# Order of the loads and stores between the shared expert and the routed experts

## The diff under test

On SyncE, the second part of wdn and the store of the third group of output rows move ahead of the wait for the scatter; the load of lo[0] moves ahead of the first part of wdn. The waits move with the transfers that they guard. LATE are the column bounds of the parts: 2176 KB, 1536 KB and 512 KB; what lies behind LATE[2] (1152 KB) is loaded earlier.

```diff
             out_init(0)
             out_init(1)
+            sp.wait_ge(sgu_done, FIC * (NG - 1))
+            sp.dma_start(wdn[:, LATE[0]:LATE[1]], d["wdn"][:, LATE[0]:LATE[1]]).then_inc(wdn_in, 16)
+            out_init(2)
             sp.wait_ge(scattered, 16 * 2 * NT)
             for b in range(2):
                 xs_load(b, b)
-            sp.dma_start(wdn[:, 0:LATE[0]], d["wdn"][:, 0:LATE[0]]).then_inc(wdn_in, 16)
-            sp.wait_ge(sgu_done, FIC * (NG - 1))
-            sp.dma_start(wdn[:, LATE[0]:LATE[1]], d["wdn"][:, LATE[0]:LATE[1]]).then_inc(wdn_in, 16)
-            out_init(2)
             sp.wait_ge(slots_ok, 2)
             sp.wait_ge(init_in, 16 * (NG - 1))
             low_load(0, 0)
+            sp.dma_start(wdn[:, 0:LATE[0]], d["wdn"][:, 0:LATE[0]]).then_inc(wdn_in, 16)
             sp.wait_ge(sgu_done, FIC * NG)
             sp.dma_start(wdn[:, LATE[1]:LATE[2]], d["wdn"][:, LATE[1]:LATE[2]]).then_inc(wdn_in, 16)
             low_load(1, 1)
```

## What the kernel has to compute

```python
def _expert(h, g, u, d):
    return jnp.einsum('...i,hi->...h', jax.nn.silu(h @ g.T) * (h @ u.T), d)
shared_out = _expert(x, sg, su, sd)            # H = 256, I = 704
logits = x @ wr.T + rb
probs = jax.nn.softmax(logits, axis=-1)
scores, idx = jax.lax.top_k(probs, TOP_K)      # 2 of 7
scores = scores / scores.sum(axis=-1, keepdims=True)
w = jnp.sum(scores[..., None] * jax.nn.one_hot(idx, E_ROUTED, dtype=x.dtype), axis=-2)
out = shared_out
for e in range(E_ROUTED):
    out = out + w[..., e:e + 1] * _expert(x, rg[e], ru[e], rd[e])
...
h = h + _L0_ffn_ref(_layernorm(h, axis=-1), ...)
```

## The kernel as it stood

| | |
|---|---|
| time before, median of 3 runs | 1391.51 us (1389.14 to 1399.07) |
| profiled execution, its own time | 1394.84 us |
| span of its trace | 1393.2 us |
| PE (TensorE matmuls) busy | 1358.0 us, 97% |
| DVE, ACT, POOL busy | 77%, 53%, 34% |
| mean granted TensorE clock | 0.99 |
| chain of work that ended last | PE 92%, DVE 4%, issue 1%, ACT 1% |
| moved from and to device memory | 115 GB/s over the span |

### Profiler output for the unedited kernel

How to read it: one execution, slowest core, us unless ns; L and a number is a source line. 1 busy time by engine, 2 the same in 40 slices (tenths; PEclk the granted TensorE clock), 3 DMA queues, 4 the chain that set the end, 5 groups by cost and what they waited for, 6 DMA issues and landing times.

```text
span 1393.2 us, 25852 instructions
## 1 busy us (share of the span) xinstructions
PE 1358.0 (97%) x8557; PEld 1237.9 (89%) x8558; DVE 1071.5 (77%) x2025; ACT 737.6 (53%) x1391; POOL 469.2 (34%) x435
## 2 busy tenths in 40 slices
PE   7999999999999999999999999999999989999996
PEld 6899999999999999998988778888888889999996
DVE  6788888878978977888888876777665467788785
ACT  4655766576566656765532665777632323333332
POOL 6532243224322332245168303444406312222222
PEclk9999999999999999999999999999999999999999
DMA  7423113212311321210123412000163587777783
GB/s 210 161 95 108 64 49 125 93 47 80 119 65 47 122 94 47 100 67 28 46 101 111 136 61 87 30 23 30 66 259 107 189 291 251 248 247 246 245 250 97
DMA packets 46406, 168.73 MB, mean 121 GB/s; under 512 B 7024, under 2 KB 26608, under 8 KB 37776
## 3 DMA queue, kind: packets, MB, share of 16 engines
q1 hardware_dynamic: 30048, 116.75, 23.1%
q0 software_dynamic: 16304, 51.28, 13.0%
HBM read 118.96 MB, written 41.17 MB: 115 GB/s over the span
## 4 chain that ended last, share of the span: by engine, by line
PE 92%; DVE 4%; issue 1%; ACT 1%; DMA 0%; POOL 0%; POOLq 0%; DVEq 0%; ACTq 0%
PE bank L766 26%; PE bank L768 25%; PE bank L767 25%; PE bank L969 4%; PE bank L934 2%; PE bank L1089 2%; PE bank L760 1%; PE bank L738 1%; PE bank L940 1%; DVE hTl L1595 1%; PE bank L960 1%; PE bank L704 1%; PE bank L1108 1%; PE bank L730 1%; PE bank L1036 0%
## 5 line engine op out<-in xcount | busy, mean ns | idle before, releaser
L1595 DVE TENSOR_TENSOR hTl<-hTr,hTh 128x512 fp32r<-128x512 f32 x192 | 204.7, 1090 | 62.6 <-ACT hTh L1197 62.5
L766 PE MATMUL bank<-w2h,hTh 128*128 128x256 f32 x768 | 221.5, 288 | 2.0 <-DVE hTl L1595 2.0
L547 POOL TENSOR_TENSOR ares<-an,rows_mem 128x1024 f32<-128x1024 f32 x24 | 85.1, 3546 | 395.8 <-DVE an L1563 395.8
L767 PE MATMUL bank<-w2l,hTh 128*128 128x256 f32 x768 | 217.2, 283 | 0.0
L768 PE MATMUL bank<-w2h,hTl 128*128 128x256 f32 x768 | 217.2, 283 | 0.0
L1194 ACT ACTIVATE hTr<-bank,colv 128x512 f32<-128x512 f32 x192 | 131.9, 687 | 121.4 <-PE bank L768 120.2
L766 PE MATMUL bank<-aTh,w1h 128*128 128x512 f32 x384 | 149.9, 390 | 0.0
L767 PE MATMUL bank<-aTl,w1h 128*128 128x512 f32 x384 | 149.7, 390 | 0.0
L768 PE MATMUL bank<-aTh,w1l 128*128 128x512 f32 x384 | 149.5, 389 | 0.0
L766 PEld LDWEIGHTS bank<-w2h,hTh 128*128 128x128 f32 x768 | 147.0, 191 | 2.5 <-DVE hTl L1595 2.4
L767 PEld LDWEIGHTS bank<-w2l,hTh 128*128 128x128 f32 x768 | 147.2, 192 | 0.1
(11 more groups left out here) (308 smaller groups left out, 3700.7 us busy)
## 6 DMA issues: line engine op xcount, KB each, us to landing
lo<-wg_lo SPq DMA_DIRECT2D x38, 1408.0 KB, 5.6
px<-in_wgu POOLq DMA_DIRECT2D x22, 448.0 KB, 4.8
wg_hi<-ph POOLq DMA_DIRECT2D x22, 448.0 KB, 2.9
wg_lo<-pl POOLq DMA_DIRECT2D x22, 448.0 KB, 4.3
wgh<-wg_hi SPq DMA_DIRECT2D x7, 1408.0 KB, 15.8
w1r<-in_w1T SPq DMA_DIRECT2D x6, 1024.0 KB, 4.8
w2r<-in_w2T SPq DMA_DIRECT2D x6, 1024.0 KB, 4.7
slots_x<-zero POOLq DMA_DIRECT2D x40, 130.0 KB, 4.8
```

The lines of the kernel that those rows point to most:

```text
L547: pool.tensor_tensor(ares[b][:], an[b][:], ln1row[:, 0, ds(l * D, D)].unsqueeze(1).to_broadcast([P, GT, D]), ALU.mult)\
L766: pe.matmul(dst, wh, xh, start=first, stop=False, skip_group_check=shared)
L767: pe.matmul(dst, wh, xl, start=False, stop=False, skip_group_check=shared)
L1595: dve.tensor_tensor(part, whole, high_part, ALU.subtract).then_inc(ok, 1)
```

## On the chip

Run time went down by 0.5%.

With the change the kernel takes 1384.32 us (median of 22 runs, 1382.46 to 1394.51) against 1391.8 us (median of 22 runs, 1389.14 to 1401.11) of the kernel before. The ratio is 0.995, with a 95% interval of 0.9934 to 0.9966: 4.7 to 9.2 us of 1391.8 us.

The account below looks back on a forecast made before the run. The prediction took TensorE to bound the kernel, its matmuls being 92% of the chain of waits. Removing 4.2 us of hole and 1.7 us of slow clock gave 1391.5 - 5.9 = 1385.6 us, range 1381 to 1390 us.

Parts of the forecast that it names:

- The hole and its size: At the hand-over from shared expert to first routed tile, TensorE's 4.65 us gap shrinks to about 0.4 us: 4.2 us removed.
- The clock: First half of the first routed tile, 3.6 us at granted clock 0.52, would run at full clock: 1.7 us removed.
- The sum: 4.2 us of hole plus 1.7 us of slow clock, 5.9 us in all, kept to the end: 1385.6 us.
- The landing times: After the change, store lands near 1098, lo near 1103.7, wdn behind it about 1109, next 1.9 MB by 1114.
- The strongest way to the other side: 1.5 MB of wdn holds back the last scatters; ending about 15 us later, lo lands past 1118.2, time about 1393 us.

## Looking back

### Why the prediction was right

The main cause of the measured 7.5 us between the medians (ratio 0.995, 4.7 to 9.2 us) is that the low weights (lo) of the first routed tile, 1.4 MB, no longer arrive after the shared expert has ended, and that 1.5 MB of down weights and a store have left the stretch of the queue behind the scatter, so that nothing else arrives late in their place. Before, the low weights went out 1.0 us before the last shared matmul started and the tile began 4.92 us after that; now they go out 14.1 us before it, are there 8.5 us early, and the tile begins after 0.20 us. They were late because the load waited for a store that stood behind 3.7 MB of down weights (wdn) on the same queue. The run that isolates it moved only the 1.5 MB of down weights and the store ahead of the wait for the scatter, and left the low load behind the rest: it has the whole gain, a ratio of 0.9948 and 6.24 us up to the end of the second routed tile's products, the same as the change. With the low load alone put ahead of 2.2 MB of the down weights, the hole ahead of the first tile was gone as well, but the ratio was 0.9992 (0.9969 to 1.0014): TensorE waited for the third tile's rows instead.

Point by point:

- **The hole and its size.** Forecast was that 4.2 us would go, with 0.4 us left for reading the expert's register. Measured were 4.72 us from start to start (4.92 less 0.20): no idle time is left ahead of the first tile, where 0.45 us is seen ahead of the second.
- **The clock.** Forecast was 1.7 us from a first tile at full clock. Measured were 1.55 us: 3.98 us for its products instead of 5.53, with the granted clock at 1.00 where it had been 0.52 in the first half of the tile.
- **The sum.** 5.9 us were forecast, and 6.24 us are seen between the traces: the hole was put 0.5 us too small and the clock 0.15 us too large. The predicted 1385.6 us lies 1.3 us above the measured 1384.32, inside the spread of the runs.
- **The landing times.** Forecast were the store near 1098, lo near 1103.7, the first wdn part near 1109 and the next 1.9 MB by 1114. Measured, less the 4.56 us by which the trace after runs late, were 1098.2, 1104.8, 1110.9, and for the 1.9 MB 1112.7 (the last wdn part) and 1116.4 (the second low load). So lo, said to follow the store at once, went out 1.0 us after the store had landed. The first wdn part landed 6.1 us behind lo, where 5.4 us had been worked out from the rate of a busy window. The second low load was 2.4 us late. All of this cost nothing, as each had time in hand: 8.5 us for lo, 2.1 us for the down weights as a whole (1117.3, and VectorE took them at 1119.37), 3.6 us for the second low load (1121.0, and its tile began at 1124.64).
- **The rows that weren't weighed.** The third tile's rows are on the same queue behind all of these, and the prediction gave them no time at all. They landed at 1121.3, 0.8 us before TensorE took them at 1122.04. In the kernel before they had been 0.1 us early, and 0.2 us in the changed kernel with its low load put behind 2.2 MB of down weights. That they didn't become the next hole was, as far as the prediction goes, luck.
- **The strongest way to the other side.** It was that 1.5 MB of down weights beside the last scatters would hold them back by 15 us. The trace after doesn't show it. While the part was moved, from 1088.3 to 1095.8, the scatters were issued 1.27 to 1.49 us apart, against 1.27 to 2.04 us among the last fourteen before. The last one started 1.28 us ahead of the addition of group 2's shared output (1096.92 and 1098.20), where before both started at 1093.57. Two lines of the timeline of POOL after:

```profile
1090.35 0.97 POOL L683 DMA_INDIRECT slots_x<-hx,sloti  x1 [0.30 <-issue]
1091.62 0.96 POOL L683 DMA_INDIRECT slots_x<-hx,sloti  x1 [0.30 <-issue]
```

- **What the prediction left out.** It told the story through lo and its store alone, and by that story moving lo ahead of 2.2 MB of down weights should have been as good. It wasn't: with only that move the first tile started without a hole, but TensorE then stood 5.02 us for the third tile's rows, and the ratio was 0.9992 (0.9969 to 1.0014). With those 2.2 MB of the changed kernel put behind both low loads it stood 5.65 us for the same rows, and the ratio was 1.0019 (0.999 to 1.0047). The cause beneath the wait is therefore that the queue has too much to move between the scatter and the second tile. Moving 1.5 MB ahead of that, and nothing else, gave 5.11 of the 6.24 us. Moving only the store gave 3.66 us; in its trace 1.5 us more went to a slow clock, which one trace can't put down to that order.

The Trainium skill (DMA: Bandwidth & Descriptors, Anatomy of one DMA) says that the transfer engines don't wait on semaphores, that any wait is made by the issuing sequencer before dispatch. The trace before agrees: the load of lo isn't in the queue until 1112.30, one microsecond after the store landed (1097.89 + 13.4 = 1111.3), and the windows before show the transfer engines with little to do while the wait runs out (share 0.09 at 31 GB/s) and busy again behind it (0.46, then 0.93):

```profile
1110.00:1112.00 2.00, 1.78 (x15) 1.44 (x14) 1.47 (x5) 0.28 (x1) 0.00 (x0) 1.00 0.09 31
1112.00:1114.00 2.00, 1.57 (x13) 1.37 (x12) 1.17 (x5) 0.39 (x1) 0.00 (x0) 1.00 0.46 107
1114.00:1116.00 2.00, 0.00 (x0) 0.00 (x0) 0.89 (x2) 0.00 (x0) 0.00 (x0) 0.71 0.93 377
```

So about two microseconds of the queue's time went by unused just where it was short of time.

### What to carry to other kernels

Where one queue feeds the next stage, add up the bytes between the last wait of the old stage and the first uses of the new one, and look at every user, not only the one that waits now: here lo, the down weights and the third tile's rows each became the last when the order was changed without taking bytes out of the stretch. The cure is to start early what can start early, ahead of a wait that it doesn't need: here 1.5 MB went out 13.6 us sooner (1088.32 - 4.56 = 1083.76 instead of 1097.41). A hole that is closed on TensorE also gives back the slow clock behind it, a third of the hole's length here (1.55 us on 4.72 us).

### What the runs showed of the hardware that was not expected

**The clock after a short hole isn't one thing.** With only the store moved ahead of the scatter wait, TensorE stood 0.97 us ahead of the first tile and the clock then fell to 0.50, which cost 1.5 us on the tile (5.51 us instead of 3.98). With only the 1.5 MB wdn part moved ahead it stood 0.86 us, and later 1.24 us, and the clock stayed at 1.00 throughout. It needn't be the order of the transfers that tells the two apart, for the same is seen where all eight traces (before, after and six experiments) run the same instructions on TensorE. At the start of the shared expert TensorE stands 0.59 us in each. Behind that the clock was at 0.50 to 0.52 in four traces (those before and after the change among them) and at 1.00 in the other four. From there to the last shared matmul it took 107.0 us before, 105.4 us after and 102.5 to 102.6 us in the four at full clock. The windows behind that start, in the kernel before and then in the one with only the wdn part early (span, then busy time and instructions of PE, PEld, DVE, ACT and POOL, clock, DMA share, GB/s):

```profile
1005.60:1012.00 6.40, 5.81 (x17) 4.48 (x17) 1.38 (x4) 2.21 (x3) 0.16 (x1) 0.50 1.02 429
```

```profile
1005.40:1011.80 6.40, 5.81 (x37) 5.12 (x37) 3.19 (x6) 3.01 (x4) 0.16 (x1) 1.00 1.00 424
```

What decides between the two isn't shown by these runs.

**What is ahead of a transfer sets its time as much as its size does.** The low load took 5.6 to 5.7 us at the head of the queue, 10.5 us behind 2.2 MB, and behind 3.7 MB 13.7 us or, issued sooner after them, 15.4 us. Rows of 130 KB took 2.1 us at the head and 11.2 us behind 3.6 MB. The Trainium skill (DMA: Bandwidth & Descriptors, Queues, rings and completion order) says that on each transfer engine descriptors are taken in the order of the ring; these times agree.

**The trace of the whole program varies by several microseconds long before the change.** Both kernels run the same instructions there, but in the profiled execution of the changed kernel VectorE is busy without a break from 40 to 50 us and TensorE only for 4.71 of 10 us. SyncE's next load of first-layer weights (w1r) goes out at 122.20 us before and at 128.52 after; of these 6.3 us 4.56 are left where the shared expert ends, mostly because the kernel before took 1.6 us longer over its shared expert, at the low clock told above. The window before, and then that after:

```profile
40.00:50.00 10.00, 8.61 (x73) 8.40 (x72) 5.89 (x11) 4.87 (x8) 8.69 (x4) 1.00 0.78 313
```

```profile
40.00:50.00 10.00, 4.71 (x26) 4.01 (x25) 10.00 (x7) 1.13 (x2) 9.22 (x9) 0.80 0.96 368
```

The subtractions that split h (L1595, median 692 ns) take up to 4083 ns there after and up to 3418 ns before. In the trace after, four of them take 8.24 us from 40.73 on, while GpSimd runs two operations on 128x1024 (L547 and L552) from 42.69 to 47.81. In the trace before, four take 2.48 us from 41.92 on, and it is GpSimd's operation (L547), begun at 42.19, that takes 5.60 us instead of 2.35. So the two engines look as if one held the other up, and which of them is held differs between executions; no run tests it. A longest subtraction of 4.08 us came in the traces of the changed kernel and of two experiments, one of 3.41 to 3.94 us in those of the kernel before and the other four, so it isn't tied to the change. Largely by this and by the clock behind the 0.59 us of idle time, the last shared matmul starts anywhere from 1107.97 to 1119.50 us in the eight traces. That is why the stretches here are measured from that matmul, and why the spans of single traces can't be compared.
